# Three masks moved, 22 pick jobs and 10 gathers, two additions between the last masks

### Which function is being tuned?

```python
h = tok(x)                                  # [32, 128, 128], a function of the token number
z = softmax((q - k) * SCALE, axis=-1) * v   # q, k, v of layernorm(h), each head's 16 channels
h = h + (layernorm(h) + z @ W_proj + b_proj)
p = softmax(layernorm(h) @ Ws + bs)         # 8 experts, the best one is taken
xt = layernorm(h)
h = h + p.max() * (gelu(xt @ W1[e] + b1[e]) @ W2[e] + b2[e])
```

### What was edited?

Two of the 24 pick jobs become gathers: 22 pick jobs (11 groups) and 10 gathers, which are stored in parts of 4, 4 and 2. Of the six masks of part 1, those of tiles 3, 4 and 5 move behind the splits of the last two table tiles, and tile 2's moves from step 9 to step 10. Part 3 of the masks has 768 tokens in place of 1024. The joins of groups 4 and 5 move between the third and the fourth mask of part 3, and the last three groups are stored one by one.

```diff
--- before.py
+++ after.py
@@ -41,7 +41,7 @@
 STEPS = TILES + E - 1
 WIDE = D + 2
 JOBS = TOKENS // P
-MM_JOBS = 24
+MM_JOBS = 22
 DMA_JOBS = JOBS - MM_JOBS
 MM_TOKENS = MM_JOBS * P
 DMA_TOKENS = DMA_JOBS * P
@@ -51,8 +51,8 @@
 EARLY_TOKENS = FIRST_GROUPS * GROUP * P
 LATE_TOKENS = MM_TOKENS - EARLY_TOKENS
 PICK_PARTS = ((0, 4 * P), (4 * P, 8 * P), (8 * P, 16 * P), (16 * P, MM_TOKENS))
-STORES = ((0, 2), (2, 4), (4, 6), (6, 8), (8, 10), (10, 11), (11, GROUPS))
-COPIES_AHEAD = (4, 4, 8, 8, 10, 11, 11)
+STORES = ((0, 2), (2, 4), (4, 6), (6, 8), (8, 9), (9, 10), (10, GROUPS))
+COPIES_AHEAD = (4, 4, 8, 8, 9, 10, 10)
 LAST_OUT = QUARTER
 
 TWO_PI_BELOW = 6.283185
@@ -101,7 +101,7 @@
     SORT_EARLY = 2 * P
     WEIGHED = {5: (0, 2), 6: (2, 4), 7: (4, 6), 8: (6, 8), 9: (8, 10), 10: (10, 11), 11: (11, 12)}
     POOL_TILES = 4
-    SECOND = {9: (0, 1, 2), 10: (3, 4, 5)}
+    SECOND = {9: (0, 1), 10: (2,)}
     STAGED = {0: (4, 5), 2: (6, 7, 8), 3: (9, 10, 11)}
 
     SINE_TILES = ((1, 2, HALF), (2, 4, 0), (4, 6, HALF))
@@ -351,7 +351,7 @@
         table_out = sem("table_out")
         tok_places = sem("tok_places")
 
-        DMA_PARTS = ((0, 4), (4, 6), (6, DMA_JOBS))
+        DMA_PARTS = ((0, 4), (4, 8), (8, DMA_JOBS))
         rows_got = [sem(f"rows_got{i}") for i in range(len(DMA_PARTS))]
         out_done = sem("out_done")
         ctx.enter_context(nc.allow_low_precision("sums of small whole numbers are exact"))
@@ -1276,13 +1276,18 @@
                                      ALU.mult, ALU.add).then_inc(tab_done, 1)
             high_and_low(TILES - 2)
             rest_and_low_of_last()
+            for t in range(3, TILES):
+                picking(t, 1)
             for t in range(TILES):
                 picking(t, 2)
             for c in range(FIRST_GROUPS):
                 join(c)
             for t in range(TILES):
                 picking(t, 3)
-            for c in range(FIRST_GROUPS, GROUPS):
+                if t == 2:
+                    join(4)
+                    join(5)
+            for c in range(6, GROUPS):
                 join(c)
```

### What did one profiled run look like?

The page is one execution under the profiler, slowest core; times in us unless marked ns, Lnnn a source line. Parts: engine busy times, 40 slices in busy tenths (PEclk is TensorE's granted clock), DMA queues, the critical chain, the costliest instruction groups (busy, mean ns, idle before and its releaser), DMA issues.

```text
span 79.0 us, 1833 instructions
## 1 busy us (share of the span) xinstructions
PE 69.8 (88%) x530; PEld 58.7 (74%) x532; DVE 57.4 (73%) x187; ACT 36.8 (47%) x109; POOL 46.6 (59%) x82
## 2 busy tenths in 40 slices
PE   4999998686999479999999999999999989999900
PEld 1295375355874338998999999999999969999800
DVE  1149986787899799634844776998889999995330
ACT  2986914314335853872555566966603051313100
POOL 7896734960268880887886868506740568685000
PEclk9999999999999999999999999999999999999995
DMA  0889999999700000012100700001211013755952
GB/s 20 258 283 305 388 387 426 433 415 413 297 17 8 0 0 6 21 46 74 36 9 5 202 0 13 0 0 33 66 33 42 8 33 109 256 183 186 312 176 81
DMA packets 5473, 11.02 MB, mean 140 GB/s; under 512 B 1272, under 2 KB 3772, under 8 KB 5080
## 3 DMA queue, kind: packets, MB, share of 16 engines
q1 hardware_dynamic: 3578, 8.37, 28.3%
q10 hardware_dynamic: 1134, 1.66, 5.9%
q0 software_dynamic: 752, 0.88, 4.3%
HBM read 8.06 MB, written 2.84 MB: 138 GB/s over the span
## 4 chain that ended last, share of the span: by engine, by line
PE 45%; DVE 36%; issue 8%; DVEq 4%; ACT 2%
PE ps L904 11%; PE ps L702 6%; PE ps L867 5%; PE ps L839 5%; PE ps L738 5%; DVE pick_late L1239 4%; DVE acc L1210 4%; PE ps L711 4%; PE ps L876 3%; DVE y L1198 3%; DVE pick_early L1239 3%; DVE sort_pick L1129 2%; DVE stats L980 2%; DVE expert_weights L1152 2%; DVEq L1124 2%
## 5 line engine op out<-in xcount | busy, mean ns | idle before, releaser
L644 ACT ACTIVATE act_hid<-ps,expert_weights 128x128 f32<-128x128 f32 x52 | 14.9, 369 | 8.2 <-PE ps L867 7.5
L867 PE MATMUL ps<-xT,expert_weights 128*128 (+1 forms) x104 | 14.0, 278 | 0.3
L876 PE MATMUL ps<-expert_weights,act_hid 128*128 (+1 forms) x104 | 13.6, 276 | 0.0
L867 PEld LDWEIGHTS ps<-xT,expert_weights 128*128 128x128 f32 x104 | 12.6, 192 | 0.6 <-issue 0.6
L876 PEld LDWEIGHTS ps<-expert_weights,act_hid 128*128 128x128 f32 x104 | 12.6, 192 | 0.0
L545 POOL DMA_INDIRECT attention<-table_rows,tok_place x8 | 8.1, 1017 | 5.8 <-DMA table_rows<-acc 3.7
L904 PE MATMUL ps<-table,pick_late 128*128 128x256 f32 x80 | 11.4, 291 | 0.1
L702 PE MATMUL ps<-zeros 128*128 128x512 bf16 x26 | 9.8, 485 | 1.2 <-DVE zeros L963 1.2
L904 PEld LDWEIGHTS ps<-table,pick_late 128*128 128x128 f32 x80 | 10.1, 189 | 0.3 <-DVE pick_late L1239 0.3
L522 POOL DMA_INDIRECT rows_by_expert<-wide_rows,source_int x6 | 7.4, 1239 | 3.6 <-issue 3.6
L529 POOL DMA_INDIRECT tok_place<-row_places,tok x8 | 7.9, 992 | 2.4 <-issue 2.4
(11 more groups left out here) (163 smaller groups left out, 134.1 us busy)
## 6 DMA issues: line engine op xcount, KB each, us to landing
expert_weights<-w SPq DMA_DIRECT2D x1, 2064.0 KB, 12.4
expert_weights<-w SPq DMA_DIRECT2D x1, 2048.0 KB, 16.8
mm_in<-x_mm SPq DMA_DIRECT2D x1, 1536.0 KB, 7.4
out<-attention ACTq DMA_DIRECT2D x5, 256.0 KB, 2.9
b_sb<-b SPq DMA_DIRECT2D x1, 512.0 KB, 17.6
acc<-rows_by_expert SPq DMA_DIRECT2D x1, 390.0 KB
table_rows<-acc SPq DMA_DIRECT2D x5, 64.0 KB, 1.5
w<-weights SPq DMA_DIRECT2D x1, 260.0 KB, 2.7
```

The source lines that it names most:

```text
L644: act.activation(act_hid[:, b % 2, c, :], ps_hid[b % 2][:, c, :], ACT.Gelu, bias=w1_step[b][:, F + c:F + c + 1]).then_inc(gelu_done, 1)
L867: mm = pe.matmul(ps_hid[b % 2][:, c, :], w1_step[b][:, c * P:(c + 1) * P], xT[:, one(b, b - experts[b]), :], start=True, stop=True)
L876: mm = pe.matmul(ps_y[b % 2], act_hid[:, b % 2, c, :], w2_sb[:, one(b, experts[b]), c, :], start=(c == 0), stop=(c == FC - 1))
```

### How long did it take before?

| | |
|---|---|
| time, median of 3 (lowest, highest) | 81.04 us (80.6, 81.56) |
| the profiled execution: its own time, its span | 80.81 us, 79.0 us |
| busy share of the span: PE, DVE, POOL, ACT | 88%, 73%, 59%, 47% |
| chain that ended last: PE, DVE | 45%, 36% |
| start to start of the last pick groups on TensorE | 1.38 us |
| last join (VectorE) | 75.07 to 75.76 us |
| last store of picked rows: issued, to landing | 75.8 us, 2.2 us |
| last gather: started, to landing | 71.51 us, 4.8 us |
| last store of gathered rows: issued, to landing | 76.3 us, 2.0 us |

### What happened to the run time?

Run time went up by 2.6%.

The kernel after takes 83.92 us (83.06 to 84.59), beside 81.15 us for the kernel before on the same chip. The ratio is 1.0258, with a 95% interval of 1.0147 to 1.0368: slower by 1.5 to 3.7%, where 80.7 us and a small gain were forecast.

The account below looks back on a forecast made before the run. The prediction took GpSimd's gather strand to set the end: last gather's start 72.8 + landing 3.2 + 2.7 to the end = a span of 78.7 us, plus about 2 us for the execution, so 80.7 us, range 79.5 to 82.0.

Parts of the forecast that it names:

- The last addition can come about 1.35 us earlier: VectorE's last addition to the table, at 59.62 us before, comes about 1.35 us earlier once three 512-token masks leave its way.
- No stall on TensorE, and a strand 1.38 us shorter: TensorE's pick groups never wait for moved masks; six groups left in place of seven end the strand 1.38 us earlier.
- the forecast 65.1: On VectorE, the 1024-token masks were to end near 65.1 us, unchanged, with as much work before them as now.
- the span of 79.0: Span before the change, from which the prediction took TensorE's strand 1.38 us down to about 77.6 us.
- Ten gathers put the last at 60.85 + 9 x 1.33 = 72.8 us: GpSimd's gathers start at about 60.85 us, 1.33 us from start to start; the last starts 1.3 us later than before.
- The last gather lands after 3.2 us, and from there it is 2.7 us to the end: End of GpSimd's strand: landing taken as 3.2 us, between 2.6 and 4.8, then 2.7 us, giving a span of 78.7.
- The way to slower that I named: GpSimd's last gather still stands 4.8 us behind the stores, making 82.4 us; slower by over 1% had chance 0.20.
- The span of 80.3: Span forecast if GpSimd's last gather lands after 4.8 us; the prediction made 82.4 us of it.

### Why was the prediction wrong?

**The main cause.** VectorE's masks of 1024 tokens (token numbers compared with row numbers, for the picks on TensorE), run one behind the other, kept GpSimd's first gather (an indirect DMA that it issues) from ending: it took 5.01 us, where the gathers of the kernel before took 0.95 to 1.05. The second and third met masks of 768 tokens and took 1.92 and 1.41 us. Against the 0.95 us of a free gather that is 4.06 + 0.96 + 0.46 = 5.5 us, all of it on the strand that sets the end. Three runs show that it is the masks, and their move from ahead of the last addition to the table to behind it. With the three masks moved alone, in the kernel with 24 pick jobs and 8 gathers, the first two gathers took 5.16 and 4.69 us and the kernel 84.44 us, 4.2% over the one before. With the masks back in their old place, and 22 jobs and 10 gathers, no gather took over 1.37 us and the kernel 81.29 us, within 1% of the one before. With ten of the masks replaced by sums that keep VectorE busy for as long, the first gather took 0.98 us. So it is not that VectorE works, but something in how a mask (one tensor of SBUF compared with a number per row, a result of equal size to SBUF) does, which a sum (one tensor of SBUF in, one number per row out) lacks.

The Trainium skill, "SBUF — State Buffer", section "SBUF: two separate sides", says that VectorE and GpSimd share a pair of SBUF ports as an exclusive lock, which VectorE takes for an operation that uses both ports on one tensor, and that the other then waits for the whole instruction; GpSimd writes its DMA descriptors through it. In the same section it counts a mask's kind of operation (`tensor_scalar`) among those that can take both ports, and a reduce among those that never do on trn2. By that rule a gather can be held by masks and not by sums, and these runs agree (5.01 beside 0.98 us). It also says that the one that starts first has the ports for its whole instruction. That accounts for a wait of one mask, 0.74 us, while the gather of 5.01 us outlasted six; and it doesn't tell the two orders apart, since the first gather started while a mask was running in the kernel before (1.05 us) as well as after (5.01 us).

**"The last addition can come about 1.35 us earlier"** with three masks out of its way: right. From the end of the last expert matmuls to its start it went from 1.56 to 0.27 us. The profiled execution was also 1.0 us earlier well ahead of the moved masks (the first mask of all started at 48.88 and not 49.87); the last addition moves by as much between the experiments too (57.3 to 58.8 us with the masks moved).

**"No stall on TensorE, and a strand 1.38 us shorter"**, by one pick group less: right in kind. The groups went on at 1.37 us from start to start, and the last join ended at 73.2, where it was 75.8; 1.0 us of these 2.6 is the early execution, and so is most of what put the end of the 1024-token masks at 63.9 and not at the forecast 65.1. The forecast subtracted from the wrong end, as this strand had not set the span of 79.0: its last store had landed at 78.0, and that of the gathered rows at 78.6 (2.3 us behind its issue, not 2.0). It didn't count, as gathers set the end after the change too.

**"Ten gathers put the last at 60.85 + 9 x 1.33 = 72.8 us"**: this is the step that failed, the pitch of 1.33 us from gather to gather. The first gather started at 59.87, 0.98 us before the forecast, and the nine steps to the last took 16.8 us and not 12.0: 5.5 us of holding, less 0.07 us in each of nine steps, since a gather without masks beside it takes 0.95 and not 1.02 us. I carried the pitch of the old order over to a new one without asking what ran on VectorE beside each gather. The old pitch of 1.33 us may already have held a trace of it: it is twice the 0.66 us from mask to mask, where gathers with no mask beside them go at 1.26.

**"The last gather lands after 3.2 us, and from there it is 2.7 us to the end"**: 2.66 and 2.10 us, so 76.69 + 2.66 + 2.10 = 81.45 us of span. This gave back 1.14 us, so that 3.87 us too many at the last gather's start made 2.7 us too many in the span. That the total was not further off is partly luck, as the two misses go against each other.

**The way to slower that I named**, the last gather's landing delayed to 4.8 us behind the stores, wasn't the one that came: it landed in 2.7 us. (The span of 80.3 and the 2 us beside it make 82.3, not 82.4.)

**What stays open** is why a gather among the same masks gets through in one order and not in another. Gathers of the runs, each timed against the nearest start of a mask of 1024 tokens, or of 768 where it says so:

| kernel, gather | start of the gather | took |
|---|---|---|
| before, first | 0.12 us ahead of a mask, inside the series | 1.05 us |
| before, fourth | 0.11 us ahead of the first mask of the second series, behind joins | 1.03 us |
| masks in their old place, 10 gathers: first | 0.10 us ahead of a mask, inside the series | 1.04 us |
| the same, fourth | 0.11 us ahead of three masks of 768, behind joins | 1.37 us |
| the same, sixth | 0.01 us behind the second of two masks of 768 | 0.96 us |
| after, first | 0.04 us behind the first mask, which follows masks of 512 tokens | 5.01 us |
| after, third | 0.03 us behind the first of two masks of 768, behind joins | 1.41 us |
| masks moved alone, first | 0.02 us behind the first mask, which follows masks of 512 tokens | 5.16 us |
| masks moved alone, second | 0.19 us behind the first mask of the second series, which follows joins | 4.69 us |
| small sums between the masks, first | 0.03 us behind the first mask, which follows masks of 512 tokens | 4.85 us |
| one sum ahead of the moved masks, first | 0.11 us ahead of the first mask, during a mask of 512 | 5.17 us |

The place within a mask does not decide it alone (the last row beside the first two), and breaks of 0.14 us without such an operation did not end it. Every gather of 1.37 us and more began with the first mask behind joins or behind the masks of 512 tokens, from 0.19 us behind its start to 0.47 us ahead, and those that began beside later masks took 0.95 to 1.14. But the fourth gather of the kernel before began with such a first mask too and was short, so that is a pattern and no mechanism. Holding the first gather until the second or third mask of the series was not tried.

### What carries over to other kernels?

Before an operation of VectorE is moved next to indirect DMAs that GpSimd issues, read each issue's own duration in the trace, not the pitch, and what VectorE runs beside it: here a series of compares of one SBUF tensor, written back to SBUF at full size, held an issue of 0.95 us for up to 5.17 us. If both must run at once, try beside them work on VectorE that did not hold the gathers (sums, additions with one input in PSUM), and the masks behind or ahead. A step that makes the gathers' input ready earlier is worth only what the gathers can then use: holding them for 4.8 us cost nothing here.

### What did the runs show that I had not expected?

- A series of six masks delays a gather by 4 us, but a gather delays a mask by little: in the kernel before the longest mask beside a gather took 0.77 us, where most took 0.75. The most in any run was 0.2 us, for a last mask of 768 tokens (0.81 and 0.60 us).
- Issues with only sums or joins beside them took 0.95 to 0.98 us, issues that got through beside masks 0.95 to 1.14, and issues that were held 1.37 to 5.17.
- A wait of 4.8 us ahead of the gathers left the time where it was (83.54 us in one run, 83.06 to 84.59 without), as the two gathers behind the first were then not held.
- The landing of the last gather went from 2.4 to 4.8 us between kernels: 4.8 where it started at 71.5 or 72.5 us, among the last stores of picked rows, and 2.4 to 3.1 where it started at 74.5 or later. That the stores made the difference was not tried.
